# A spiking two-layer block: residual added on GpSimd, and weights loaded behind the first tiles of x

**Trace summary.** How to read it: one execution, slowest core, us unless ns; L and a number is a source line. 1 busy time by engine, 2 the same in 40 slices (tenths; PEclk the granted TensorE clock), 3 DMA queues, 4 the chain that set the end, 5 groups by cost and what they waited for, 6 DMA issues and landing times.

```text
span 1739.6 us, 22886 instructions
## 1 busy us (share of the span) xinstructions
PE 1566.4 (90%) x9300; PEld 906.5 (52%) x9300; DVE 1469.4 (84%) x2088; ACT 817.2 (47%) x691; POOL 21.4 (1%) x28
## 2 busy tenths in 40 slices
PE   0304999999999999999999999999999999999998
PEld 0202555555555555555555555555555555555554
DVE  5996777777677688897898999999999999999994
ACT  1504555555555555555544654454445544544440
POOL 0400000000000000000000000000000000000000
PEclk9656999999999999999999999999999999999999
DMA  9982666666666666445888878777787787777831
GB/s 331 360 306 93 259 252 235 236 245 255 260 259 259 259 255 254 199 201 226 310 296 292 332 284 315 287 298 274 275 324 273 284 319 283 298 273 278 320 141 56
DMA packets 125930, 459.03 MB, mean 264 GB/s; under 512 B 13568, under 2 KB 15104, under 8 KB 125696
## 3 DMA queue, kind: packets, MB, share of 16 engines
q1 hardware_dynamic: 119040, 452.82, 68.4%
q10 hardware_dynamic: 6784, 4.74, 0.9%
HBM read 264.85 MB, written 192.68 MB: 263 GB/s over the span
## 4 chain that ended last, share of the span: by engine, by line
PE 63%; DVE 31%; issue 4%; ACT 1%; DMA 1%; DVEq 0%; ACTq 0%
PE psum L712 38%; PE psum L729 25%; DVE lif_state L559 7%; DVE x_mem L562 7%; DVE spikes_mem L387 5%; DVE mem L505 3%; DVE spikes_mem L574 2%; DVE mem L574 2%; DVE mem L628 2%; DMA mem<-in_L_conv_fc_w 1%; ACT x_mem L297 1%; DVE tiny L372 1%; DVE tiny L371 1%; DVE h_moments L582 1%; ACT mem L306 0%
## 5 line engine op out<-in xcount | busy, mean ns | idle before, releaser
L712 PE MATMUL psum<-mem 128*128 128x392 fp8e4 x4608 | 772.6, 329 | 28.2 <-DVE mem L497 24.8
L712 PEld LDWEIGHTS psum<-mem 128*128 128x128 f16 x4608 | 446.7, 97 | 353.9 <-issue 30.4
L505 DVE BATCH_NORM_STATS2 mem<-mem 128x6 f32<-128x392 f32 x768 | 378.2, 555 | 173.6 <-ACT mem L306 172.8
L313 ACT ACTIVATE x_mem<-x_mem,affine 128x1568 f32<-128x1568 f32 x192 | 315.0, 1686 | 375.3 <-DMA x_mem<-h_spill 359.1
L306 ACT ACTIVATE mem<-psum 128x1568 f32<-128x1568 f32 x192 | 283.4, 1476 | 363.3 <-PE psum L712 360.7
L559 DVE SCALAR_TENSOR_TENSOR lif_state<-x_mem 128x784 f32<-128x784 f32 x288 | 267.0, 965 | 3.5 <-ACT x_mem L313 3.4
L562 DVE SCALAR_TENSOR_TENSOR x_mem<-lif_state,x_mem 128x784 f32<-128x784 f32 x288 | 267.4, 966 | 0.6
L729 PE MATMUL psum<-mem,w_hi 128*128 128x392 fp8e4 x1152 | 244.4, 328 | 12.6 <-DVE mem L574 12.6
L729 PE MATMUL psum<-spikes_mem,w_hi 128*128 128x392 fp8e4 x1152 | 239.2, 329 | 13.5 <-DVE spikes_mem L574 13.5
L729 PE MATMUL psum<-mem,w_lo 128*128 128x392 fp8e4 x1152 | 244.2, 328 | 0.0
L729 PE MATMUL psum<-spikes_mem,w_lo 128*128 128x392 fp8e4 x1152 | 239.4, 329 | 0.0
(11 more groups left out here) (87 smaller groups left out, 284.1 us busy)
## 6 DMA issues: line engine op xcount, KB each, us to landing
h_spill<-mem SPq DMA_DIRECT2D x192, 784.0 KB, 3.7
x_mem<-h_spill SPq DMA_DIRECT2D x96, 1568.0 KB, 8.5
x_mem<-in_x SPq DMA_DIRECT2D x112, 588.0 KB, 8.2
mem<-in_x SPq DMA_DIRECT2D x64, 588.0 KB, 11.5
out<-mem SPq DMA_DIRECT2D x64, 588.0 KB, 4.9
mem<-in_L_conv_fc_w ACTq DMA_DIRECT2D x2, 2304.0 KB, 19.9
par<-in_L_conv_fc_b ACTq DMA_DIRECT2D x1, 1.5 KB, 20.4
par<-in_L_conv_fc_gamma ACTq DMA_DIRECT2D x1, 1.5 KB, 20.3
```

The costliest lines, as they stand in the source:

```text
L313: act.activation(hid[:, u % UNITS, i, :], hid[:, u % UNITS, i, :], ACT.Identity, scale=affine2[:, 0, m:m + 1], bias=affine2[:, 1, m:m + 1] ...
L505: ins = dve.bn_stats(h_stats[:, m, s * T + t, :], stage[:, j % STAGES, t * PN:(t + 1) * PN])
L712: ins = pe.matmul(halves[:, j % 2, t, :], w[:, k, m * P:(m + 1) * P], spikes1[:, s % SPIKE_RING, k, t * PN:(t + 1) * PN], start=(n == 0), ...
```

**Timings so far.**

| | before |
|---|---|
| median of 3 runs | 1741.96 us (1741.03 to 1742.26) |
| the profiled execution | 1741.44 us, span 1739.6 us |
| TensorE busy | 1566.4 us (90%) |
| VectorE busy | 1469.4 us (84%) |
| ScalarE busy | 817.2 us (47%) |
| GpSimd busy | 21.4 us (1%) |
| VectorE's results (L628), 128x1568, 47 of them | 86.8 us busy, 1848 ns each; 44.3 us idle before them, ended by TensorE |
| HBM | 264.85 MB read, 192.68 MB written |

**Computes.**

```python
def batchnorm(x, gamma, beta):      # mean and variance over T, B and N, per channel
    return gamma * (x - mean) * rsqrt(var + EPS) + beta

def lif(x_seq):                     # over the T time steps; TAU = 1.5
    v = 0
    for x in x_seq:
        v = v + (x - v) / TAU
        s = (v >= 1.0)
        v = v * (1.0 - s)

# x: (T, B, C, N) = (4, 32, 384, 196), H = 1536, all float32
h = groupnorm(x)                    # per (t, b): 16 groups along axis 1 of v.reshape(B_, 16, C_ // 16, H_, W_)
h = lif(batchnorm(h, fc2_gamma, fc2_beta))
h = einsum('tbcn,hc->tbhn', h, fc1_w) + fc1_b
h = lif(batchnorm(h, fc1_gamma, fc1_beta))
out = x + einsum('tbhn,ch->tbcn', h, fc2_w) + fc2_b
```

**Change tried.** Three things change. ScalarE evicts each result of the first 15 pairs from PSUM with scale and bias into one of two buffers in SBUF, and GpSimd adds that buffer to the residual in SBUF; the last pair keeps the old way on VectorE. On ScalarE the eviction of a result stands behind the scaling of further units, and the bias is no longer added to the residual apart; the result is stored once GpSimd has added it, and two more units of the next pair are asked for ahead of that store. At the head the loads of the weights move from ScalarE's queue, where they came first, into SyncE's, behind tiles 2 and 5 of x; VectorE takes the weights' scales behind the statistics of tiles 4 and 7, with one reduction of absolute values in place of a maximum, a minimum and their combination. The first layer's parameters are loaded behind all of x, and the four small operations on them stand behind the first spikes.

```diff
@@ -28,7 +28,9 @@
 SPIKE_RING = 3
 STAGES = 4
 UNITS = 6
+W_AFTER = (2, 5)
 RESIDS = 3
+EVICTED = 2
 LAST = G - 3
 EARLY = LAST - 4
...
@@ -82,7 +84,8 @@
 
 
         SPIKES = KC * TN // 4
-        WORDS = 2 * KC * H // 2 + HC * G * T * 6 + SPIKE_RING * SPIKES + STAGES * TN + KC * PN
+        WORDS = max(2 * KC * H // 2 + HC * G * T * 6 + SPIKE_RING * SPIKES + STAGES * TN + KC * PN,
+                    HC * TN // 4 + RESIDS * KC * TN + EVICTED * TN)
         mem = sb("mem", [P, WORDS], F32)
...
         lif2_state = sb("lif2_state", [P, 2, 2 * PN], F32)
         resid = mem[:, SP2:SP2 + RESIDS * KC * TN].rearrange("p (r u k n) -> p r u k n", r=RESIDS, u=T * PAIR, k=KC)
-        assert SP2 + RESIDS * KC * TN <= WORDS
+        o = SP2 + RESIDS * KC * TN
+        evicted = mem[:, o:o + EVICTED * TN].rearrange("p (r u n) -> p r u n", r=EVICTED, u=T * PAIR)
 
         o = over_w1
...
@@ -181,6 +187,10 @@
                 if g >= XRING:
                     sp.wait_ge(x_free, g - XRING + 1)
                 load_tile(g, g % XRING)
+                if g == W_AFTER[0]:
+                    sp.dma_start(w1_nat, fc1_w.rearrange("(m p) c -> p m c", p=P)).then_inc(w_loaded[0], 16)
+                if g == W_AFTER[1]:
+                    sp.dma_start(w2_nat, fc2_w.rearrange("(p k) h -> p k h", k=KC)).then_inc(w_loaded[1], 16)
 
             def reload(s):
...
@@ -220,6 +230,8 @@
                              resid[:, n % RESIDS, t * PAIR:(t + 1) * PAIR, :, :].rearrange("p b k n -> p b (k n)")
                              ).then_inc(stored[n % RESIDS], 16)
 
+            for i, v in enumerate((fc1_b, fc1_gamma, fc1_beta)):
+                sp.dma_start(par1[:, i, :], v.rearrange("(m p) -> p m", p=P)).then_inc(par1_loaded, 16)
             reload(XRING)
             for s in range(LAST):
...
@@ -242,11 +254,13 @@
             for n in range(1, G):
                 load_hidden((n + 1) * HP)
                 load_hidden((n + 1) * HP + 1)
-                sp.wait_ge(g2_read, n * KC)
+                load_hidden((n + 1) * HP + 2)
+                load_hidden((n + 1) * HP + 3)
+                sp.wait_ge(resid_added, n * KC)
                 for t in range(T):
                     store_result(n - 1, t)
-                for q in range(2, HP):
-                    load_hidden((n + 1) * HP + q)
+                load_hidden((n + 1) * HP + 4)
+                load_hidden((n + 1) * HP + 5)
                 load_resid(n + 2)
             for t in range(T):
...
@@ -256,12 +270,8 @@
 
         @block.scalar
         def _(act):
-            act.dma_start(w1_nat, fc1_w.rearrange("(m p) c -> p m c", p=P)).then_inc(w_loaded[0], 16)
-            act.dma_start(w2_nat, fc2_w.rearrange("(p k) h -> p k h", k=KC)).then_inc(w_loaded[1], 16)
             for i, v in enumerate((fc2_b, fc2_gamma, fc2_beta)):
-                act.dma_start(par2[:, i, :], v.rearrange("(p k) -> p k", k=KC)).then_inc(par_loaded, 16)
-            for i, v in enumerate((fc1_b, fc1_gamma, fc1_beta)):
-                act.dma_start(par1[:, i, :], v.rearrange("(m p) -> p m", p=P)).then_inc(par_loaded, 16)
+                act.dma_start(par2[:, i, :], v.rearrange("(p k) -> p k", k=KC)).then_inc(par2_loaded, 16)
 
             act.wait_ge(w_scales, 1)
...
@@ -345,15 +355,29 @@
             for i in range(2):
                 scale_hidden(HP - 1, i)
 
-            for n in range(G):
+            def result(n, k):
+                e = n * KC + k
+                act.wait_ge(g2_done, e + 1)
+                if e >= EVICTED:
+                    act.wait_ge(resid_added, e - EVICTED + 1)
+                act.activation(evicted[:, e % EVICTED, :, :], by_sample[:, e % 2, :, :], ACT.Identity,
+                               scale=scale2[:, 1, k:k + 1], bias=par2[:, 0, k:k + 1]).then_inc(g2_read, 1)
+
+            for r in range(STAGES):
+                act.wait_ge(h_stored[r], 16 * len(JOBS) // STAGES)
+            act.wait_ge(affine2_ready, HP)
+            for n in range(G - 1):
                 for k in range(KC):
-                    if n < G - 1:
-                        for u in ((n + 1) * HP + 2 * k, (n + 1) * HP + 2 * k + 1):
-                            for i in range(2):
-                                scale_hidden(u, i)
-                    act.wait_ge(resid_loaded[n % RESIDS], 16 * T * (n // RESIDS + 1))
-                    v = resid[:, n % RESIDS, :, k, :]
-                    act.activation(v, v, ACT.Identity, scale=1.0, bias=par2[:, 0, k:k + 1]).then_inc(resid_biased, 1)
+                    for u in ((n + 1) * HP + 2 * k, (n + 1) * HP + 2 * k + 1):
+                        for i in range(2):
+                            scale_hidden(u, i)
+                    if k > 0:
+                        result(n, k - 1)
+                result(n, KC - 1)
+            act.wait_ge(resid_loaded[(G - 1) % RESIDS], 16 * T * ((G - 1) // RESIDS + 1))
+            for k in range(KC):
+                v = resid[:, (G - 1) % RESIDS, :, k, :]
+                act.activation(v, v, ACT.Identity, scale=1.0, bias=par2[:, 0, k:k + 1]).then_inc(resid_biased, 1)
 
         @block.vector
...
@@ -364,13 +388,10 @@
                 ins.then_inc(dve_step, 1)
                 dve.wait_ge(dve_step, count[0])
 
-            for n, (w, sc, rows) in enumerate(((w1_nat, scale1, HC), (w2_nat, scale2, KC))):
+            def weight_scales(n, w, sc, rows):
                 dve.wait_ge(w_loaded[n], 16)
                 big = tiny[:, 0, 0:rows]
-                least = tiny[:, 1, 0:rows]
-                link(dve.tensor_reduce(big, w, AX.X, ALU.max))
-                link(dve.tensor_reduce(least, w, AX.X, ALU.min))
-                link(dve.scalar_tensor_tensor(out=big, in0=least, scalar=-1.0, in1=big, op0=ALU.mult, op1=ALU.max))
+                link(dve.tensor_reduce(big, w, AX.X, ALU.max, apply_absolute_value=True))
                 link(dve.tensor_scalar(big, big, 2.0 ** -100, None, ALU.max))
                 expo = tiny[:, 1, 0:rows].bitcast(I32)
...
@@ -386,6 +407,10 @@
                         e = (g * T + t) * KC + k
                         ins = dve.bn_stats(stats[:, 6 * e:6 * e + 6], x_ring[:, r, t, :, k, :])
                 ins.then_inc(x_free, 1)
+                if g == W_AFTER[0] + 2:
+                    weight_scales(0, w1_nat, scale1, HC)
+                if g == W_AFTER[1] + 2:
+                    weight_scales(1, w2_nat, scale2, KC)
             dve.wait_ge(x_free, G)
 
...
@@ -462,10 +487,6 @@
             inv = scale1[:, 1, :]
             bias, gamma, beta = par1[:, 0, :], par1[:, 1, :], par1[:, 2, :]
             inv_squared, gain, inv_gain, offset = (fixed[:, i, :] for i in range(4))
-            link(dve.tensor_tensor(inv_squared, inv, inv, ALU.mult))
-            link(dve.tensor_scalar(gain, gamma, 1.0 / TAU, None, ALU.mult))
-            link(dve.tensor_tensor(inv_gain, gain, inv, ALU.mult))
-            link(dve.tensor_scalar(offset, beta, 1.0 / TAU, None, ALU.mult))
 
             HALF = KC * N
             LIF1_OPS = 2 * PAIR * (T - 1)
@@ -509,6 +530,12 @@
             for i in range(LIF1_OPS):
                 lif1(0, i)
             fire1(0)
+            dve.wait_ge(par1_loaded, 48)
+            link(dve.tensor_tensor(inv_squared, inv, inv, ALU.mult))
+            link(dve.tensor_scalar(gain, gamma, 1.0 / TAU, None, ALU.mult))
+            link(dve.tensor_tensor(inv_gain, gain, inv, ALU.mult))
+            link(dve.tensor_scalar(offset, beta, 1.0 / TAU, None, ALU.mult))
+
             def gather_early(m):
 
...
@@ -624,7 +651,7 @@
             def result(n, k):
                 e = n * KC + k
                 dve.wait_ge(g2_done, e + 1)
-                dve.wait_ge(resid_biased, e + 1)
+                dve.wait_ge(resid_biased, k + 1)
                 dve.scalar_tensor_tensor(out=resid[:, n % RESIDS, :, k, :], in0=by_sample[:, e % 2, :, :],
                                          scalar=scale2[:, 1, k:k + 1], in1=resid[:, n % RESIDS, :, k, :],
                                          op0=ALU.mult, op1=ALU.add).then_inc(g2_read, 1)
@@ -635,19 +662,13 @@
                     for i in range(6):
                         lif2(u, 0, i)
                         lif2(u + 1, 1, i)
-                        if g == 0 and i == 2:
-                            result(n - 1, 0)
-                        if g == 1 and i == 3:
-                            result(n - 1, 2)
                     fire2(u, 0)
                     fire2(u + 1, 1)
-                    if g == 0:
-                        result(n - 1, 1)
             result(G - 1, 0)
             result(G - 1, 1)
             k, n = KC - 1, G - 1
             half = (n * KC + k) % 2
-            dve.wait_ge(resid_biased, G * KC)
+            dve.wait_ge(resid_biased, KC)
             for t in range(T):
                 at_t = slice(t * PAIR, (t + 1) * PAIR)
...
@@ -671,6 +692,14 @@
                 else:
                     cols, high, low = C, w2_hi[:, q - 9, :], w2_lo[:, q - 9, :]
```

(14 more changed lines are left out.)

**Estimate beforehand.** The prediction took VectorE's 42.6 us plus 9.3 us of excluded GpSimd adds to bound each second-half pair at 52 us, and transfers to bound the head; 1742 - 16 (head) + 33 (pairs) gave about 1760 us, range 1698 to 1785.

**Outcome.** Slower: a run takes 2.5% more time than it did.

The changed kernel took 1784.19 us (median of 4 runs, 1783.09 to 1786.01) against 1741.5 us for the kernel before (median of 4 runs): a ratio of 1.0246, 95% interval 1.0228 to 1.0263, or 42.7 us slower. The span of its profiled execution is 1782.0 us.

A forecast was written before the change was run, and what follows sets the result against it.

The forecast's parts named there:

- each blocks the other for a whole instruction: Second half: a two-input VectorE instruction and a GpSimd one reading SBUF block each other; taken from the skill, no row showing it.
- Exclusion, and slower: Second half: threshold steps and adds exclude each other, 52 us a pair, 2.2 above before, +33 us; slower given 0.57.
- The 7.2 us a pair: Second half: VectorE time the change takes off the path, 107 us in 15 pairs.
- The price of an add: Second half: each of 45 GpSimd adds of 1568 columns estimated at 3.1 us, 140 us in all.
- 42.6 us put down for VectorE: Second half: VectorE's threshold steps and six spike writes in a pair, without results.
- When an add gets in: Second half: adds simply add 9.3 us a pair to VectorE's 42.6; no term for a late add.
- The sum: Whole kernel: 1742 - 16 + 33, about 1760 us.
- The head: Start of kernel: transfers take 109 us at 395 GB/s, statistics end near 114 us, about 16 us earlier.
- The rival: Second half: engines overlap, TensorE's 48.4 us bound the pair, 1704 us in all; faster overall given 0.39.

**Why the direction was right and the size wrong.**

**The main cause.** The kernel became 42.7 us slower because VectorE's threshold steps, which read two tensors from SBUF, and GpSimd's add, which reads SBUF, don't run at the same time. With a maximum that reads one tensor in place of each step, in the same order and as long, the kernel took 1702.8 us instead of 1784.2; with a GpSimd write of equal size that reads nothing and the real steps, 1704.0 us (one run). Both remove the whole loss, and TensorE then runs through the second half at 48.1 us a pair.

The Trainium skill, "SBUF — State Buffer", section "Who interferes with whom", says that a VectorE instruction with two SBUF inputs contends with a GpSimd instruction that reads SBUF and not with one that only writes. The runs agree on both: adds were kept out for up to 33 us beside two-tensor steps, took 3.5 us beside one-tensor steps, and memsets took 1.40 us throughout. They don't show that it is VectorE's second input, since the one-tensor maximum also wrote 2 columns instead of 784. Nor is the count of tensors the whole rule: a spike write reads one, and two of them that met an add took 3.76 us instead of 3.48. That each blocks the other for a whole instruction, as the prediction had it by the same section of the Trainium skill, fits VectorE, which stood for one add at a time, but not the add: one that was released at 1179.25 us stood while 22 VectorE instructions ended.

**Exclusion, and slower: right.** The prediction took it that the two engines exclude each other and put a pair at 52 us; the traces before the change could not show it, as GpSimd's work there ran beside statistics with one operand. Measured was 52.76 us a pair against 49.77, and it is made up as forecast: VectorE's own instructions and behind them the three adds. The 7.2 us a pair by which the prediction eased VectorE hold idle time too (three results of 1.85 us are 5.5), but its sum doesn't use them.

**The price of an add: too low.** The prediction estimated 3.1 us by a line through GpSimd instructions of 384 and 512 columns whose output, and one input, were float16. The float32 add of 1568 columns took 3.51 us. Three of them make 10.5 us a pair instead of 9.3, and with the 42.6 us put down for VectorE the pair is 53.1 in the sum; VectorE's own part measured 42.2 (41.3 us without a break and 0.9 for the first step). The Trainium skill, "GPSIMD Engine Reference", section "Elementwise — side-by-side cycle accounting", has 4497 ns for a float32 add of 2048 columns; in proportion that is an estimate of 3.44 us, which the measured 3.51 bears out.

**When an add gets in: the step that was missing.** The prediction priced the adds as 45 more instructions in VectorE's time, taken in turn, and put nothing down for an add that comes late. In the changed kernel they aren't taken in turn. VectorE's steps follow each other so closely that the next starts before the last has ended (one every 0.885 us, each 0.97 us long), and the first add of each pair waited for a break of the whole stream: released at 1179.25 us, it ended at 1205.33, 3.4 us behind VectorE's last instruction. Behind it stood ScalarE, whose third eviction of a pair needs the buffer of the first, behind ScalarE stood the scaling that feeds VectorE, and TensorE's half of PSUM. With adds of one column the wait stands alone: 0.19 us of work, 24 us of waiting, and 1734.1 us, 31 us over the 1702.8 with one-tensor steps, as VectorE then waits for ScalarE after each stretch. The full adds put 50 us on top of that.

Inside a pair the lateness of a full add costs little: the pair took 52.76 us with late adds and 52.26 where VectorE was made to halt for every add. At the end of the half no next pair hides it: the first add of the last three was released at 1707.58 and ended at 1732.97 us, 3.4 us behind VectorE's last spike write, and only then could TensorE go on, with 42.8 us of matmuls left instead of 26.8. The kernel in which VectorE halts for every add took 1762.9 us in all. It also shows that an add need not always wait for a break: those that came within 4.9 us of a restart of VectorE got in between two instructions. What decides it stays open.

**The sum.** It was 1742 - 16 + 33, about 1760 us, 25 below what came. The second half cost more than 33: the pairs 14 x (52.76 - 49.77) = 41.9 us; TensorE has 42.8 us of matmuls behind its last wait instead of 26.8, 16.0 us; and the first pair took 47.2 instead of 51.4 us, -4.3. That makes 53.6 us; against the kernel with the new head and the old second half, 1729.2 us, it is 55. So of the 25 us some 9 lie in the pairs, 12 at the two ends, for which the prediction had no term, and 3 to 4 in the head.

**The head: right in kind, 16 us was too much.** It gave 12.7 (1741.84 - 1729.17): the statistics ended at 118.3 us, not at 114, and the first matmul came 11.5 us earlier. The forecast let the transfers set the end: 109 us at 395 GB/s and 5 us behind that. But VectorE waited 13.1 us for x early on, for the last time before 39 us, and then had both weight reductions (4.9 us each) and the rest of the statistics to do; the last 96 took 45 us without a break.

**The rival.** If both engines could overlap, 1704 us was the forecast; the run with one-tensor steps took 1702.8. That it agrees so closely is in part luck: the forecast had 16 us from the head and 22 behind it, and the runs gave 12.7 and 26.4 (1729.2 - 1702.8).

**What to carry to other kernels.**

Before work goes from VectorE to GpSimd, look at what VectorE's instructions of that stretch read from SBUF. Beside steps that read two tensors nothing was gained here: the adds took their whole time from VectorE's, and GpSimd's add (3.51 us) was longer than VectorE's own operation with PSUM as one input (1.85 us). An add kept out by a dense stream waited here for up to 33 us, until the stream broke off, so nothing that feeds the stream should wait in order behind it. When two engines exclude each other, work out the first and the last round by themselves, as the sum of both holds only in between. And a change of several parts may hide a gain: the head alone is worth 12 us here.

**What the hardware showed that was not expected.**

- A GpSimd add of one column, 0.19 us when free, was kept out for 24 us in most pairs and up to 33 us by VectorE's stream of two-tensor steps and spike writes; a full add for so long that its row reached 36.4 us.
- It was not always so. Where VectorE halted for each add, an add released at 1214.90 us, 4.0 us after VectorE's restart, got in between two steps that would otherwise have followed without a break; one released 7.1 us after a restart (at 1187.33 us) stood until the halt, 20.2 us later.
- VectorE waits too, but for one instruction: a step that came while an add ran lasted 2.81 us instead of 0.97, and in the run with one-tensor steps a spike write (128x3136, one tensor read) lasted up to 3.82 us instead of 1.78.
- A GpSimd row's length holds the waiting: a mean of 11.4 us stood for a middle row of 3.5 us. Shortest, middle and longest tell it at once.
